# A first mixture with 512 tokens moving, and large copies issued by ScalarE during the first attention

**Trace summary.** How to read it: one execution, slowest core, us unless ns; L and a number is a source line. 1 busy time by engine, 2 the same in 40 slices (tenths; PEclk the granted TensorE clock), 3 DMA queues, 4 the chain that set the end, 5 groups by cost and what they waited for, 6 DMA issues and landing times. The chain is left out here.

```text
span 3459.3 us, 65793 instructions
## 1 busy us (share of the span) xinstructions
PE 2808.0 (81%) x21026; PEld 1983.8 (57%) x21027; DVE 1892.7 (55%) x3886; ACT 1432.1 (41%) x3183; POOL 865.2 (25%) x867
## 2 busy tenths in 40 slices
PE   1999999997889373699956559948638999999998
PEld 0344444443767252567644548738527888888886
DVE  7899999992652587521355521164663434444333
ACT  0677777776222352323223315513332333333332
POOL 3022222100001455120310060155322333322332
PEclk9999999998999797599977579979868999999999
DMA  6133333322401100311230024431132222222222
GB/s 193 37 106 108 100 102 107 106 56 76 135 0 51 30 28 7 125 53 61 69 131 0 8 96 137 122 92 51 41 116 92 73 75 66 71 74 71 74 74 64
DMA packets 255163, 266.55 MB, mean 77 GB/s; under 512 B 51011, under 2 KB 207328, under 8 KB 254966
## 3 DMA queue, kind: packets, MB, share of 16 engines
q1 hardware_dynamic: 245750, 238.84, 23.0%
q0 software_dynamic: 9216, 25.12, 2.1%
HBM read 184.69 MB, written 83.76 MB: 78 GB/s over the span
## 5 line engine op out<-in xcount | busy, mean ns | idle before, releaser
L683 DVE TENSOR_REDUCE l0a_mx<-l0a_ps_a 128x4 f32<-128x1024 f32 x512 | 597.2, 1217 | 57.8 <-PE l0a_ps_a L559 51.3
L648 ACT ACTIVATE l0a_pr<-l0a_ps_e 128x512 f32<-128x512 f32 x1024 | 534.3, 600 | 116.3 <-PE l0a_ps_e L570 116.1
L3597 POOL TENSOR_TENSOR x_res<-x_res,l3f_wb 128x512 f32<-128x512 f32 x192 | 249.1, 1297 | 655.5 <-ACT x_res L3560 574.0
L3646 DVE TENSOR_TENSOR x_res<-x_res,l3f_ps_u 128x512 f32<-128x512 f32 x192 | 132.2, 688 | 370.2 <-POOL x_res L3597 370.2
L570 PE MATMUL l0a_ps_e<-l0a_q,l0a_k 128*128 128x256 bf16 x2048 | 325.1, 277 | 4.9 <-ACT l0a_pr L648 4.9
L3566 ACT ACTIVATE l3f_hh<-x_res 128x512 fp32r<-128x512 f32 x192 | 121.4, 632 | 443.5 <-DVE x_res L3646 443.5
L3463 PE MATMUL l3f_ps_g<-l3f_xt,l3e_gate 128*128 128x512 f32 x1152 | 303.3, 399 | 0.0
L3463 PE MATMUL l3f_ps_u<-l3f_xt,l3e_up 128*128 128x512 f32 x1152 | 294.4, 391 | 0.0
L586 PE MATMUL l0a_ps_m<-l0a_pr,l0a_v 128*20 128x256 f32 x4096 | 272.4, 384 | 0.1
L570 PEld LDWEIGHTS l0a_ps_e<-l0a_q,l0a_k 128*128 128x128 bf16 x2048 | 146.4, 98 | 196.6 <-ACT l0a_pr L648 129.4
L3491 PE MATMUL l3f_ps_y<-l3f_hh,l3e_down 128*128 128x512 f32 x768 | 239.2, 393 | 18.3 <-DVE l3f_hl L3652 18.3
(11 more groups left out here) (542 smaller groups left out, 5105.7 us busy)
## 6 DMA issues: line engine op xcount, KB each, us to landing
l3f_wb<-l_token_weights SPq DMA_DIRECT2D x128, 192.0 KB, 2.8
l3f_wb<-l_token_weights SPq DMA_DIRECT2D x128, 128.0 KB, 3.0
l0a_q<-l0a_qs SPq DMA_DIRECT2D x128, 96.0 KB
l0a_k<-l0a_ks SPq DMA_DIRECT2D x128, 96.0 KB
slots_in<-zero SPq DMA_DIRECT2D x1, 10240.0 KB, 33.1
l2e_xi<-slots_in SPq DMA_DIRECT2D x80, 128.0 KB, 2.1
slots_out<-l2e_yo SPq DMA_DIRECT2D x80, 128.0 KB, 1.7
l3f_wb<-l_token_weights SPq DMA_DIRECT2D x128, 64.0 KB, 2.6
```

Source lines behind the costliest of these rows:

```text
L648: nc.scalar.activation(pr[(i % 2) * G + g][:], ps_e[n % EB][:], ACT.Exp).then_inc(e_done, 1)
L683: nc.vector.tensor_reduce(mx[t % 2][:, :, 2 * gp:2 * gp + 2, i].rearrange("p c g -> p g c"), ps_a[gp][:], AX.X, ALU.max).then_inc(a_free, 1)
L3597: nc.gpsimd.tensor_tensor(h(n), h(n), wb[n % 2][:], ALU.mult).then_inc(m_done, 1)
L3646: nc.vector.tensor_tensor(h(n), h(n), ps_u[n % 2][:], ALU.mult).then_inc(h_done, 1)
```

**Starting point.**

| | before |
|---|---|
| device time, median of 3 runs | 3454.31 us (3453.85 to 3458.41) |
| the profiled execution's own time | 3461.12 us |
| its span | 3459.3 us |
| mean granted TensorE clock | 0.91 |
| TensorE matmul, busy share of the span | 81% |
| VectorE, busy share | 55% |
| ScalarE, busy share | 41% |
| GpSimd, busy share | 25% |

**Reference program.**

```python
def _L0_ffn_ref(x, A, Bw, Wg):                      # E, R = 8, 64; SCALING = 4
    xf = x.reshape(-1, dim)
    logits = jnp.einsum('nd,ed->ne', xf, Wg)
    prob = jax.nn.softmax(logits, axis=-1)
    gate = jnp.argmax(prob, axis=-1)
    prob_sel = jnp.take_along_axis(prob, gate[:, None], axis=1)
    mask = jax.nn.one_hot(gate, E, dtype=xf.dtype)
    h = jnp.einsum('nd,erd->ner', xf, A)
    h = h * mask[:, :, None]
    y = jnp.einsum('ner,eor->no', h, Bw)
    y = y * SCALING * prob_sel
    ...
x = x + _L0_xattn_ref(_layernorm(x, axis=-1), ctx_2048)
x = x + _L0_ffn_ref(_layernorm(x, axis=-1), L0_ffn_A, L0_ffn_Bw, L0_ffn_Wg)
...                                                 # three more attentions and mixtures
```

**Patch.** The first mixture gets a program of its own. Four tiles (512 tokens) move through each matmul, with the weights stationary; tokens, weights and hidden values are each split in a high and a low part of type fp32r, and each product is the sum of three (high by high, high by low, low by high). The hidden values stay turned, and the output is turned back. A unit is 128 hidden rows for 512 tokens, so that there are 32 units in eight groups. The router's weights go to DRAM and come back spread over the partitions. Ten tiles are normed, turned and routed ahead of the first unit. The zeros are written in eight portions and the regrouped weights in eight portions of four transfers; ScalarE issues one portion in each of the tiles 4 to 19 of the first attention.

```diff
@@ -67,6 +67,7 @@
     def __init__(self, nc, ctx):
         self.nc, self.ctx = nc, ctx
         self.loads = []
+        self.copies = []
         self.waited = self.sem("waited")
         self.x = self.sb("x_res", [P, NT, D], F32)
         self.ident = self.sb("ident", [P, P], F32)
@@ -90,10 +91,13 @@
             load(sp)
         self.loads = []
 
-    def zero_slots(self, sp):
-
-        sp.dma_start(self.xd.rearrange("(p n) d -> p n d", p=P),
-                     self.zero[:].rearrange("p (o d) -> p o d", o=1).to_broadcast([P, SLOTS // P, D])).then_inc(self.xd_zeroed, 16)
+    ZEROING = 8
+
+    def zero_slots(self, act, part):
+
+        n = SLOTS // P // self.ZEROING
+        act.dma_start(self.xd.rearrange("(p n) d -> p n d", p=P)[:, n * part:n * (part + 1), :],
+                      self.zero[:].rearrange("p (o d) -> p o d", o=1).to_broadcast([P, n, D])).then_inc(self.xd_zeroed, 16)
 
...
@@ -659,6 +663,9 @@
                     for i in range(I):
                         for g in range(G):
                             exps(t, i, g)
+                            if i == 3 and g == 1 and t >= 4 and t - 4 < len(env.copies):
+                                copy, part = env.copies[t - 4]
+                                copy(nc.scalar, part)
                             if i == 1 and g == 0 and t + 1 < NT:
                                 take_v(t + 1, (t + 1) % 2)
                             if i == 5 and g == 0 and t + 1 < NT:
@@ -1065,72 +1072,359 @@
 
 def layer0_lora(nc, env, w):
 
-
     E, R, SCALING = w.E, w.R, 4.0
-    G, W = 2, 256
...
-    token_moe(nc, env, "l0f", G, W, E, load, route1, route_act, route2, gated=False, mult=mult, prep=prep)
+    Q4 = 4
+    TOK = Q4 * P
+    GROUPS = NT // Q4
+    UNITS = E * R // P
+    N = GROUPS * UNITS
+    TURN, LOGIT = 10, 9
+    PARTS = ((0, 0), (0, 1), (1, 0))
+    wd = nc.dram_tensor("l0_token_weights", [E, T], F32).ap()
+
+    with Stage(env, "l0f") as st:
+        wa = [st.sb(f"a{i}", [P, DC, E * R], F32R) for i in range(2)]
+        wb_ = [st.sb(f"b{i}", [P, UNITS, D], F32R) for i in range(2)]
+        wg = [st.sb(f"g{i}", [P, DC, E], F32R) for i in range(2)]
+        iota = st.sb("iota", [P, E])
+
+        with Stage(env, "l0w") as sw:
+            ps_w = [sw.ps(f"ps_w{u}", [P, TOK]) for u in range(4)]
+            turned, high, low, made = (sw.sem(n) for n in ("turned", "high", "low", "made"))
+            down = [w.bn[:, o].rearrange("p e r -> p (e r)") for o in range(DC)]
+            jobs = [([part[:, c, :] for part in wa], [(w.an[:, j, c * P:(c + 1) * P], P) for j in range(UNITS)]) for c in range(DC)]
+            jobs += [([part[:, 2 * h:2 * h + 2, :].rearrange("p j d -> p (j d)") for part in wb_],
+                      [(down[o][:, j * P:(j + 1) * P], P) for j in (2 * h, 2 * h + 1) for o in range(DC)]) for h in range(UNITS // 2)]
+            jobs += [([part[:].rearrange("p c e -> p (c e)") for part in wg], [(w.gn[:, c * P:(c + 1) * P], E) for c in range(DC)])]
...
+                @block.scalar
+                def _(act):
+                    for k, ((hi, lo), srcs) in enumerate(jobs):
+                        act.wait_ge(turned, k + 1)
+                        nc.scalar.activation(hi, ps_w[k % 4][:, 0:len(srcs) * srcs[0][1]], ACT.Copy).then_inc(high, 1)
+
+                @block.vector
+                def _(vec):
+                    for k, ((hi, lo), srcs) in enumerate(jobs):
+                        vec.wait_ge(high, k + 1)
+                        nc.vector.tensor_tensor(lo, ps_w[k % 4][:, 0:len(srcs) * srcs[0][1]], hi.bitcast(F32), ALU.subtract).then_inc(low, 1)
+                    vec.wait_ge(low, len(jobs))
+
...
+            @block.sync
+            def _(sp):
+                prepare(sp, env)
+                for q in range(GROUPS):
+                    toks = slice(TOK * q, TOK * q + TOK)
+                    sp.wait_ge(w_taken, q + 1)
+                    sp.dma_start(wd[:, toks], wts[:]).then_inc(w_stored, 16)
+                    sp.wait_ge(w_stored, 16 * q + 16)
+                    if q >= 2:
+                        sp.wait_ge(h_done, UNITS * (q - 1))
+                    for e in range(E):
+                        rows = slice(R * (e % 2), R * (e % 2) + R)
+                        sp.dma_start(wb[q % 2][rows, e // 2, :], wd[e:e + 1, toks].to_broadcast([R, TOK])).then_inc(wb_loaded[q % 2], 16)
+                    if q == 1:
+                        env.start_loads(sp)
+
+            @block.tensor
+            def _(pe):
+                prepare(pe, env)
+
+                def turn_x(t):
+                    pe.wait_ge(xn_ready, t + 1)
+                    if t >= 2:
+                        pe.wait_ge(xl_ready, t - 1)
+                    for c in range(DC):
+                        ins = nc.tensor.transpose(ps_x[t % 2][:, c * P:(c + 1) * P], xn[t % 4][:, c * P:(c + 1) * P], env.ident[:])
+                    ins.then_inc(x_turned, 1)
+
+                def logits(t):
+                    q, k = divmod(t, Q4)
+                    pe.wait_ge(xl_ready, t + 1)
+                    if t:
+                        pe.wait_ge(routed, t)
+                    factors = [(c, i, j) for c in range(DC) for i, j in PARTS]
+                    for m, (c, i, j) in enumerate(factors):
+                        ins = nc.tensor.matmul(ps_l[:, 0:E], xt[q % 4][i][:, k, c, :], wg[j][:, c, :], start=(m == 0), stop=(m == len(factors) - 1))
+                    ins.then_inc(logit_ready, 1)
+
...
+                def up(n):
+                    q, j = divmod(n, UNITS)
+                    if n >= 2:
+                        pe.wait_ge(h_done, n - 1)
+                    factors = [(c, i, m) for c in range(DC) for i, m in PARTS]
+                    for m, (c, i, part) in enumerate(factors):
+                        ins = nc.tensor.matmul(ps_h[n % 2][:].rearrange("p (k n) -> p k n", k=Q4), wa[part][:, c, j * P:(j + 1) * P],
+                                               xt[q % 4][i][:, :, c, :], start=(m == 0), stop=(m == len(factors) - 1))
+                    ins.then_inc(h_ready, 1)
+
+                def down(n):
+                    q, j = divmod(n, UNITS)
+                    pe.wait_ge(lo_ready, n + 1)
+                    if q and j == 0:
+                        pe.wait_ge(y_taken, q)
+                    for d in range(DC):
+                        for m, (i, part) in enumerate(PARTS):
+                            ins = nc.tensor.matmul(ps_y[d][:], wb_[part][:, j, d * P:(d + 1) * P], (hl if i else hh)[n % 3][:],
+                                                   start=(j == 0 and m == 0), stop=(j == UNITS - 1 and m == len(PARTS) - 1))
+                    ins.then_inc(dn_done, 1)
+
...
+                for t in range(TURN):
+                    turn_x(t)
+                    if t:
+                        logits(t - 1)
+                    if t == Q4 + 1:
+                        turn_w(0)
+                for n in range(N + 2):
+                    q, j = divmod(n, UNITS)
+                    if n < N:
+                        up(n)
+                    if n + TURN < NT:
+                        turn_x(n + TURN)
+                    if n >= 2:
+                        down(n - 2)
+                    if n + LOGIT < NT:
+                        logits(n + LOGIT)
+                    if (n + 4) % UNITS == 0 and Q4 <= n + 4 < NT:
+                        turn_w((n + 4) // Q4)
+                    if q and j in (2, 3):
+                        turn_y(q - 1, j - 2)
+                for half in range(2):
+                    turn_y(GROUPS - 1, half)
+
...
+                def high(n):
+                    act.wait_ge(h_done, n + 1)
+                    if n >= 3:
+                        act.wait_ge(dn_done, n - 2)
+                    nc.scalar.activation(hh[n % 3][:], hs[n % 2][:], ACT.Copy).then_inc(hi_ready, 1)
+
...
+                    nc.gpsimd.tensor_tensor(hl[n % 3][:], hs[n % 2][:], hh[n % 3][:].bitcast(F32), ALU.subtract).then_inc(lo_ready, 1)
...
+                def lower_x(t):
+                    q, k = divmod(t, Q4)
+                    vec.wait_ge(xt_ready, t + 1)
+                    if q >= 4:
+                        vec.wait_ge(h_ready, UNITS * (q - 3))
+                    high, low = (part[:, k].rearrange("p c n -> p (c n)") for part in xt[q % 4])
+                    nc.vector.tensor_tensor(low, ps_x[t % 2][:, 0:D], high.bitcast(F32), ALU.subtract).then_inc(xl_ready, 1)
+
+                def route(t):
+                    q, k = divmod(t, Q4)
+                    logit, best, where = lg[q % 2][:, k, :], m8[q % 2][:, k, :], i8[q % 2][:, k, :]
+                    vec.wait_ge(logit_ready, t + 1)
+                    nc.vector.tensor_copy(logit, ps_l[:, 0:E]).then_inc(routed, 1)
+                    vec.wait_ge(routed, t + 1)
+                    c.link(nc.vector.max(best, logit))
+                    c.step(nc.vector.max_index(where, best, logit))
+
...
+                def product(n):
+                    q, j = divmod(n, UNITS)
```

(262 more changed lines are left out.)

**Estimate beforehand.** The prediction took TensorE and VectorE, both nearly full, to bound the mixture, and ScalarE and TensorE the attention. Mixture 20 us less, attention about 11 us more: 9 to 10 us less, 3445 us; predicted 3444, between 3424 and 3464.

**Effect.** New time over old: 0.9921, so faster.

The changed kernel takes 3429.24 us (median of 4 runs, 3427.43 to 3432.30) against 3456.36 us before (4 runs): 27.1 us less, a ratio of 0.9921 with a 95% interval of 0.9904 to 0.9939. The profiled execution took 3432.3 us, with a span of 3430.6 us and a mean granted clock of 0.906. It was faster, as forecast, and by almost three times the 9 to 10 us of the forecast's sum.

What follows compares the result with a forecast made beforehand.

Steps and rivals of the forecast that it cites:

- 20 us less in the mixture: First mixture: about 175 us (136 units, 21 tiles routed ahead, 12 weights, statistics and table, 6 tail) against 195 us.
- 11 us more in the attention: First attention: four regrouping transfers in a row hold ScalarE about 2.5 us, TensorE losing 1.3 us in each of eight tiles.
- 4.7 us for each unit that also routes: First mixture: time of each of 22 routing units, with TensorE and VectorE both nearly full and tied by semaphores.
- 4.1 us of TensorE and 4.1 us of VectorE: First mixture, routing unit: estimated work of each engine; TensorE's includes 2.72 us for twelve matmuls, plus transposes and logits.
- the addition for coupling: First mixture, routing unit: raised 4.1 us of engine work to 4.7 us because semaphores tie two nearly full engines.
- The copies' old place: First mixture: the copies leave this stage, but nothing in it waited for them.
- Ten tiles routed ahead: First mixture, before the units: routing ten tiles ahead takes about 21 us.
- the last ten units: First mixture, units that no longer route: 3.3 us each.
- The strongest way to the other side: Mixture units at 5.3 us, VectorE's routing and TensorE blocking each other; ScalarE's issues cost 25 us: about 3472 us.

**Why the prediction was right, and by how much it fell short.**

The forecast was 3444 us, from 20 us less in the mixture and 11 us more in the attention; measured were 3429 us. The direction was right, and so were the stage that gains and the stage that loses, but the gain was forecast at little more than a third of its size. The range, 3424 to 3464 us, is 40 us wide around a forecast change of about 10 us, so that the time lies in it says little of the mechanism. The main cause of the outcome is the mixture: from the attention's last matmul to the next stage's first transpose it fell from 216.0 to 178.2 us, 37.8 us, and TensorE, which waited 24.4 us for VectorE and ScalarE in the old loop, is busy in 121.00 of 121.00 us in the new one.

**The step that failed: 4.7 us for each unit that also routes.** A unit is 128 hidden rows for 512 tokens; there are 32, and 22 of them also route a tile. I had worked out 4.1 us of TensorE and 4.1 us of VectorE for such a unit, and added 0.6 us because two nearly full engines tied by semaphores would hold each other up. They did not: units 3 to 22 took 3.93 us on average, which is TensorE's own work, as its list of waits from 890 to 1003 us is empty. All 22 took 87.2 us, against 103.4 in the forecast. That is 16 of the 18 us by which the mixture beat the forecast. The estimate of TensorE was about right; the addition for coupling was wrong, and so was the estimate that stood behind it: VectorE was busy in 67.35 of 85.00 us, about 3.1 us a unit, so only one of the two engines was nearly full. The second product runs on hidden values two units old, and ten tiles are routed ahead; before, the two engines met within one tile of 128 tokens. Whether VectorE's slack alone would have kept TensorE fed, or the distance was needed, no run shows: none shortened the distance.

**Where the 37.8 us come from.** With one float32 product in place of three fp32r products, in the new order, the stage took 190.2 us. So the new order, with its wider steps on the other engines, gives 25.8 us, of which 20.5 are idle time of TensorE and 5.3 work that it no longer does; the type gives 12.0. How much of the 25.8 the wider steps give, no run shows. With each matmul cut into two of 256 columns it took 179.5 us, so the 512 columns of a matmul give TensorE nothing by themselves: twelve matmuls of 256 columns ended after 1.66 us, six of 512 after 1.64. Before, two float32 products of 256 columns, recorded as two matmuls each, took 0.86 us to the start of the next work:

```profile
931.22 1.03 PE L837 MATMUL l0f_ps_g<-l0f_a,l0f_xt 128*128 128x256 f32 x4
932.08 0.38 PE L865 MATMUL l0f_ps_t<-ident,l0f_hm 128*128 128x128 f32 x2
```

That is 0.215 us a record and 1.7 ns a column. An fp32r matmul takes 0.227 us for 512 columns in the last mixture, 0.44 ns a column, and three of them 1.3 ns. The Trainium skill, "FP8 and Floating Point Precision", TensorE Precision Notes, says that true FP32 goes through the array in four passes. The trace agrees in the ratio, 1.7 to 0.44 ns, if an fp32r product is one pass; it records two matmuls for a float32 one.

**The attention: the right mechanism, near the right size.** I expected 11 us, from 1.3 us lost in each of eight tiles with four regrouping transfers and little in the tiles with zeros. Eight portions of zeros, 0.38 us of issuing each, cost 0.0 us. Four transfers in a row, about 2.6 us of issuing, cost 1.0 to 1.2 us a tile in six tiles and 3.9 and 2.5 us in the first two; with the half microsecond from the start the attention lagged by 13.5 us. With the old mixture and the copies moved in the same way the kernel was 8.6 us slower than before, and the attention lagged by 9.0 us. The first two tiles cost 6.4 us together only in the profiled run of the change, where the first four issues took 3.7 us and TensorE's granted clock then fell to 0.50 for some 7 us; in three other runs with four in a row they cost 2.5 to 3.1 us. With the same transfers issued one at a time the attention lagged by 0.6 us and the kernel took 3419.3 us, 10.0 us less than the change. So the loss was ScalarE's hold and not the traffic. What a tile loses goes with the length of the hold: in runs that kept the clock, 2.62 us of issuing added 1.0 us, 3.03 us added 1.4 and 3.39 us added 1.8, so by this estimate about 1.6 us of a hold cost nothing here. The Trainium skill, "DMA: Bandwidth & Descriptors", section Issuing engines are not separate DMA queues, says that issuing from several engines saves only the time of issuing, which it calls usually small beside the transfer. The trace agrees, with a median of 0.66 us for an issue beside 4.4 us from issue to landing; here that time, moved onto an engine that TensorE waits for, was the whole cost.

**The copies' old place.** I said that nothing in the mixture waited for them. That held: with the old mixture and the copies gone from it, the stage took 215.9 us against 216.0.

**The smaller terms.** Ten tiles routed ahead took 18.6 us (21 forecast), and the last ten units 3.19 us each (3.3). The strongest way to the other side, units of 5.3 us and 25 us lost in the attention, did not come near.

The stages behind the mixture are together 4.5 us shorter in the profiled run of the change than in that of before. All five later kernels show such a drift against the one trace of before, 3.8 to 8.0 us in stages with unchanged work, and that profiled run (3461.1 us) was longer than all other runs of before. So it is likely this trace that is long there, and I draw nothing from it.

**What to carry to other kernels.**

Before adding a charge for engines that hold each other up, check that both are nearly full, and look at the distance between producer and consumer in the program: with two units of distance, and VectorE busy in four fifths of the time, the pace here was that of TensorE alone. The type of the product gave half as much as the order did. Work moved onto an engine as "only an issue" should go there in pieces no longer than the slack between two waits: single holds of 0.56 us were free, about 1.6 us would have been by the estimate above (which no run tried), and 32 transfers in rows of four cost 9 to 13 us. Cutting a matmul of 512 columns into two of 256 cost TensorE nothing that shows. That doesn't hold for every width: six matmuls of 8 columns still took 0.6 us.

**What the runs showed of the hardware that was not expected.**

TensorE stayed at its lower clock through all of the ten tiles routed ahead: 0.50 of full speed, which is 1.2 GHz, from 863.4 to 882 us, while it shows 17.21 us busy in 18.60. It stayed there until 890 us, through most of the first two units. Before, the same place had 0.54 from 853 to 860 us and 1.00 after. Six logit matmuls of 8 columns there, and six later at the full clock:

```profile
867.28 1.42 PE L1197 MATMUL l0f_ps_l<-l0f_g,l0f_xt 128*128 128x8 f32 x6
...
897.45 0.73 PE L1197 MATMUL l0f_ps_l<-l0f_g,l0f_xt 128*128 128x8 f32 x6
```

And in tile 12 of the profiled run of the change the granted clock fell as a wait of 1.85 us for ScalarE ended: 1.00 from 388 to 391.6 us, 0.50 from 391.7 to 398.4, 1.00 again from 398.5. Tiles 12 and 13 together added 6.4 us there, against 2.5 to 3.1 us in the three other profiled runs with four in a row, whose longest such waits were 1.1 to 1.6 us and whose clock stayed at 1.00.
